# Six sandwich layers on 8 cores: values projected once per tile and spread by DMA copies, feed-forward chunks of two tiles across layer ends

**Profiler page.** One profiled execution on the slowest core, in us unless ns is written; L12 is line 12 of the kernel. 1 busy time (PEld: TensorE's weight loads), 2 busy tenths in 40 slices (PEclk: granted clock), 3 DMA queues, 4 the chain that ended last, 5 costly groups with the idle time before them and its releaser, 6 DMA issues. The chain is left out here.

```text
span 712.7 us, 19638 instructions; the slowest of 8 cores (700.4 to 712.7 us)
## 1 busy us (share of the span) xinstructions
PE 631.9 (89%) x6948; PEld 525.9 (74%) x6948; DVE 618.7 (87%) x2538; ACT 577.0 (81%) x1761; POOL 535.3 (75%) x593
## 2 busy tenths in 40 slices
PE   5568999999999999889989889989889989899984
PEld 5346788888777778677878777878677878778863
DVE  3687999888999988899988999998999998989845
ACT  1336788888988979888979888989888989999981
POOL 1457898688779878779878779878779877779621
PEclk9756888888999999999999999999999999999995
DMA  6520200100121100111100111100110000000000
GB/s 179 155 56 2 53 24 1 46 1 2 34 45 33 46 2 2 34 32 46 46 2 2 35 31 47 41 7 3 35 31 3 1 3 1 3 1 2 3 1 19
DMA packets 31446, 19.82 MB, mean 28 GB/s; under 512 B 10358, under 2 KB 30452, under 8 KB 31348
## 3 DMA queue, kind: packets, MB, share of 16 engines
q1 hardware_dynamic: 31348, 18.56, 9.6%
HBM read 18.23 MB, written 0.33 MB: 26 GB/s over the span
## 5 line engine op out<-in xcount | busy, mean ns | idle before, releaser
L947 PE MATMUL bank<-wqkv_hi,xw 128*128 128x512 f32 x720 | 228.0, 359 | 48.9 <-DVE rot_memory L651 43.3
L876 ACT ACTIVATE probs<-scores,nbias,rnorm 128x96 f32<-128x96 f32 x480 | 218.2, 464 | 4.4 <-DVE nbias L603 4.0
L734 POOL TENSOR_TENSOR rnorm<-sumsq,half_neg 128x8 f32<-128x8 f32 x120 | 202.0, 1684 | 0.0
L947 PEld LDWEIGHTS bank<-wqkv_hi,xw 128*128 128x128 f32 x720 | 123.6, 179 | 82.2 <-issue 38.3
L712 POOL TENSOR_TENSOR probs<-probs,rsum 128x384 f32<-128x384 f32 x120 | 100.2, 835 | 97.3 <-DVE rsum L566 96.8
L827 ACT ACTIVATE square<-bank 128x512 f32<-128x512 f32 x120 | 71.5, 596 | 72.2 <-PE bank L947 71.6
L947 PE MATMUL bank<-wqkv_lo,xw 128*128 128x512 f32 x360 | 118.8, 330 | 0.0
L725 POOL TENSOR_TENSOR rot_memory<-rot_memory 128x256 f32<-128x256 f32 x120 | 91.1, 759 | 11.7 <-DVE rot_memory L651 11.7
L561 DVE TENSOR_REDUCE sumsq<-square 128x8 f32<-128x512 f32 x120 | 81.9, 683 | 16.2 <-ACT square L827 14.5
L876 ACT ACTIVATION_READ_ACCUMULATOR probs<-scores,nbias,rnorm 128x1 f32 x480 | 94.4, 197 | 0.0
L583 DVE CUSTOM_DVE_ANT_0 scores<-bank,masks 128x96 f32<-128x96 f32 x480 | 91.3, 244 | 0.7 <-PE bank L1062 0.7
(11 more groups left out here) (107 smaller groups left out, 1232.7 us busy)
## 6 DMA issues: line engine op xcount, KB each, us to landing
wqkv<-in_Wqkv SPq DMA_DIRECT2D x24, 384.0 KB, 4.1
wo<-in_Wo SPq DMA_DIRECT2D x6, 512.0 KB, 4.0
w<-in_W SPq DMA_DIRECT2D x6, 341.0 KB
w<-in_W SPq DMA_DIRECT2D x6, 128.0 KB
rotary_sb<-in_rotary SPq DMA_DIRECT2D x1, 640.0 KB, 5.8
resid<-in_x SPq DMA_DIRECT2D x2, 256.0 KB, 4.6
fcols<-in_b SPq DMA_DIRECT2D x30, 0.5 KB
out_x<-xn SPq DMA_DIRECT2D x2, 128.0 KB, 2.0
```

Source lines behind the costliest of these rows:

```text
L734: pool.tensor_tensor(rnorm[:, u % NORM_RING, :], sumsq[:, r, 1, :], half_neg[:, 0:2 * QH], ALU.pow).then_inc(rnorm_done, 1)
L876: last = act.activation(probs[:, u % PROB_RING, h, :], scores[:, u % SCORE_RING, h, :], ACT.Exp, bias=nbias[:, u % SCORE_RING, h:h + 1], s ...
L947: last = pe.matmul(dst, xw[:, g % 2, part, window], w[:, l % 2, j, columns].rearrange("p a n -> p (a n)"), start=(i == 0), stop=(i == 2))
```

**Old kernel.**

- time, median of 3 runs: 710.05 us (709.84 to 711.04)
- the profiled execution, slowest core: 712.7 us span (cores 700.4 to 712.7)
- TensorE busy: 631.9 us (89%), 6948 matmuls
- TensorE weight loads busy: 525.9 us (74%)
- VectorE busy: 618.7 us (87%), 2538 instructions
- ScalarE busy: 577.0 us (81%)
- GpSimd busy: 535.3 us (75%)
- granted clock, mean of die 0 / die 1: 0.941 / 0.965
- DMA: 19.82 MB, mean 28 GB/s

**Reference program.**

```python
def _L0_attn_ref(x, ...):                 # 32 heads of 4, no softmax
    q, k, v = split((x @ Wqkv_w.T + Wqkv_b).reshape(B, S, 3, H, Dh))
    ctx = einsum('bhts,bshd->bthd', einsum('bthd,bshd->bhts', q, k), v)
    ctx = group_norm_over_time(ctx) * gn_w + gn_b
    return ctx @ out_w.T + out_b

def attn_layer(x, Wqkv, qs, ksc, Wo):     # 16 heads of 64, windows of 32
    q, k, v = split(x @ Wqkv, 3)
    q, k = l2norm(q) * qs, l2norm(k) * ksc
    q, k = q * cos * scale + rotate_half(q) * sin * scale, k * cos / scale + rotate_half(k) * sin / scale
    out = local_attention(q, k, v)        # each query sees its own and the last 32 keys; softmax
    return out @ Wo

def ffn_layer(x, g, bln, W1, b1, W2, b2): # hidden 341
    a, gate = split((layernorm(x) * g + bln) @ W1 + b1, 2)
    return a * gelu(gate) @ W2 + b2

x = x + _layernorm(_L0_attn_ref(_layernorm(x), ...))
z = _layernorm(x)
for i in range(6):                        # x is (4, 1024, 128), float32
    z = attn_layer(shift_tokens(z), Wqkv[i], ...) + z
    z = ffn_layer(shift_tokens(z), ln_g[i], ...) + z
return x + _layernorm(z)
```

**Modification.** Values: a tile's 128 values are projected once, two slots later (`V_LAG` 2), by three matmuls into one half of the bank; ScalarE copies 128 x 256 to a ring `raw` of six; three DMA copies per unit, issued by the sync engine, put them where the two query groups read them (96 rows for the second group, 64 for the first, and the last 32 rows of the tile before, or zeros). The output matmuls wait for them. `xw` holds 128 columns instead of 160. The weight loads are issued between the copies. The rings of `vs` and `raw`, and the slots in which weights are rounded and split and tables made, differ with it.

Feed-forward: the 30 tiles of all layers form 15 chunks of two, eight slots apart; three of them hold tile 4 of one layer and tile 0 of the next, and run their weight-dependent steps in two pieces. The last chunk has two tiles, and uses the same banks as the others. The product with the seam column moves from GpSimd to VectorE. The closing normalisation takes tiles 0, 1-2 and 3-4.

```diff
-KW = WIN + P
-WINDOW_SLOTS = (3, 2, 3, 2, 2)
-K_LAG, QT_LAG, S_LAG, MAX_LAG, EXP_LAG, RSUM_LAG, PROBS_LAG, PT_LAG, O_LAG, OT_LAG, Y_LAG, YW_LAG = (
-    1, 2, 3, 4, 4, 5, 5, 6, 6, 7, 7, 8)
-V_RING, ROT_RING, NORM_RING, Q_RING, SCORE_RING, PROB_RING, PT_RING, O_RING = 7, 3, 5, 2, 2, 3, 2, 2
-CHUNKS = [range(0, 2), range(2, 4), range(4, 5)]
-NCH = len(CHUNKS)
-FT = max(len(c) for c in CHUNKS) * P
-FTT = FT // P
+WINDOW_SLOTS = (2, 3)
+K_LAG, V_LAG, QT_LAG, S_LAG, MAX_LAG, EXP_LAG, RSUM_LAG, PROBS_LAG, PT_LAG, O_LAG, OT_LAG, Y_LAG, YW_LAG = (
+    1, 2, 2, 3, 4, 4, 5, 5, 6, 6, 7, 7, 8)
+RAW_RING, V_RING, ROT_RING, NORM_RING, Q_RING, SCORE_RING, PROB_RING, PT_RING, O_RING = 6, 5, 3, 5, 2, 2, 3, 2, 2
+COPY_TURNS = 3
+FTT = 2
+FT = FTT * P
+CHUNKS = DEPTH * TILES // FTT
+assert CHUNKS * FTT == DEPTH * TILES
+RESULTS = [range(0, 1), range(1, 3), range(3, 5)]
...
+def chunk_of(g):
+    return g // FTT
+def chunk_pieces(f):
+    pieces = []
+    for i in range(FTT):
+        l, t = divmod(FTT * f + i, TILES)
+        if pieces and pieces[-1][0] == l:
+            pieces[-1][3] += P
+        else:
+            pieces.append([l, t * P, i * P, P])
+    return pieces
+def last_layer(f):
+    return chunk_pieces(f)[-1][0]
+def chunks_through(l):
+    return chunk_of(l * TILES + TILES - 1) + 1 if l >= 0 else 0
 def chunk_slot(f):
-    l, c = divmod(f, NCH)
-    return l * UL + (CHUNKS[c][-1] + 1) * QUADS - 1 + (Y_LAG if f == DEPTH * NCH - 1 else YW_LAG)
-CHUNK_AT = {chunk_slot(f): f for f in range(DEPTH * NCH)}
+    return (FTT * f + FTT) * QUADS - 1 + (Y_LAG if f == CHUNKS - 1 else YW_LAG)
+CHUNK_AT = {chunk_slot(f): f for f in range(CHUNKS)}
...
 RESULT_SLOTS = {stage: [UNITS + n for n in slots] for stage, slots in (
-    ("straighten", (4, 7, 11)), ("transpose", (5, 8, 11)), ("stats", (7, 8, 12)), ("sum", (8, 8, 12)))}
+    ("straighten", (2, 5, 11)), ("transpose", (3, 6, 11)), ("stats", (4, 7, 12)), ("sum", (5, 7, 12)))}
...
+        raw_memory = sb("raw_memory", [P, RAW_RING * QC])
+        assert RAW_RING * QC >= S
+        raw = raw_memory[:].rearrange("p (r c) -> p r c", r=RAW_RING)
+        xnT = raw_memory[:, 0:S]
...
-        xw = sb("xw", [P, 2, 2, KW], F32R)
+        xw = sb("xw", [P, 2, 2, P], F32R)
...
+        ROUND_SLOTS = ((2, 2, 2, 2, 9, 10, 10, 10, 17, 18, 18, 18), (5, 6, 6, 6, 6, 6, 13, 14, 14, 14, 14, 14))
+        SPLIT_SLOTS = ((2, 2, 2, 2, 10, 10, 10, 10, 18, 18, 18, 18), (6, 6, 6, 6, 6, 7, 14, 14, 14, 14, 14, 15))
+        W1_SLOTS = ((2, 10), (5, 6))
+        TABLE_SLOTS = ((9, 10, 10, 17, 18), (13, 13, 14, 14, 15))
...
+            def copy_values(u):
+                t, r = u % UL // QUADS, u % V_RING
+                done, _ = copied(u)
+                sp.wait_ge(v_kept, u + 1)
+                sp.dma_start(vs[0:GK, r, 1, :], raw[GQ - WIN:P, u % RAW_RING, :]).then_inc(done, 16)
+                sp.dma_start(vs[WIN:GK, r, 0, :], raw[0:GQ, u % RAW_RING, :]).then_inc(done, 16)
+                if t > 0:
+                    sp.dma_start(vs[0:WIN, r, 0, :], raw[P - WIN:P, (u - QUADS) % RAW_RING, :]).then_inc(done, 16)
+                else:
+                    sp.dma_start(vs[0:WIN, r, 0, :].rearrange("p (j c n) -> p j c n", j=QUADS, c=2),
+                                 k_sb[0:WIN, :, :, 0:WIN]).then_inc(done, 16)
+            load_quads(0)
+            load_attention(0)
+            load_feed_forward(0)
+            sp.wait_ge(memory_set, NSET)
+            for u in range(UNITS):
+                copy_values(u)
+                l, m = u // UL + 1, u % UL
+                if l < DEPTH:
+                    if m == 0:
+                        load_quads(l)
+                    if m == ATTENTION_AT:
+                        load_attention(l)
+                    if m == FEED_FORWARD_AT:
+                        load_feed_forward(l)
...
-                columns = X[:, t * P:t * P + KW]
+                columns = X[:, WIN + t * P:WIN + (t + 1) * P]
...
+                for l, _, a, n in chunk_pieces(f):
+                    last = dve.scalar_tensor_tensor(out=hidden[0:cn, k, a:a + n], in0=value[:, a:a + n],
+                                                    scalar=fcols[0:cn, l % 2, 3 + k:4 + k],
+                                                    in1=gate[0:cn, k, a:a + n], op0=ALU.add, op1=ALU.mult)
+                last.then_inc(hid_done, 1)
...
+                if g % TILES == 0:
+                    dve.wait_ge(y_written, g + 1)
+                    column = Y[:, SEAM:SEAM + 1]
+                    dve.tensor_tensor(column, column, seam[:], ALU.mult).then_inc(y_seam, 1)
...
+                if (u := unit(n, V_LAG)) is not None:
                     act.wait_ge(v_done, u + 1)
-                    act.activation(vs[:, u % V_RING].rearrange("p g c -> p (g c)"), VP_PS[0:GK, :],
-                                   ACT.Copy).then_inc(v_kept, 1)
+                    if u >= RAW_RING - QUADS:
+                        act.wait_ge(*copied(u - (RAW_RING - QUADS)))
+                    act.activation(raw[:, u % RAW_RING, :], VP_PS[:, 0:QC], ACT.Copy).then_inc(v_kept, 1)
...
+                for l, _, a, w in chunk_pieces(f):
+                    last = act.activation(gate[0:cn, k, a:a + w], src[:, a:a + w], ACT.Gelu,
+                                          bias=fcols[0:cn, l % 2, 3 + CH + k:4 + CH + k])
+                last.then_inc(gelu_done, 1)
...
+                    for l, _, a, n in chunk_pieces(f):
+                        for i, (w, side) in enumerate(((w1_hi, fxn_hi), (w1_lo, fxn_hi), (w1_hi, fxn_lo))):
+                            last = pe.matmul(dst[0:cn, a:a + n], w[:, l % 2, c:c + cn], side[:, a:a + n],
+                                             start=(i == 0), stop=(i == 2))
...
-                    for g in range(2):
-                        last = split_product(VP_PS[0:GK, g * QC:(g + 1) * QC], u // QUADS,
-                                             slice(g * GQ, g * GQ + GK), l, j, slice(2, 3))
-                    last.then_inc(v_done, 1)
+                    split_product(VP_PS[:, 0:QC], u // QUADS, l, j, slice(2, 3)).then_inc(v_done, 1)
...
+                    pe.wait_ge(*copied(u))
```

More of the change, by code:

```diff
@@ L193, in kernel_program @@
         attn_in = sems("attn_in_even attn_in_odd")
+        v_copied = [sem(f"v_copied_turn{i}") for i in range(COPY_TURNS)]
         tables_set, w_high, w_split, xw_high, xw_ready, w1_high, w1_split = sems(
@@ L218, in kernel_program @@
         WARM_UP = 10
+        ATTENTION_AT, FEED_FORWARD_AT = 6, 15
         PIECES = QUADS * 3
[L221 to L225, removed]
+        ROUND_SLOTS = ((2, 2, 2, 2, 9, 10, 10, 10, 17, 18, 18, 18), (5, 6, 6, 6, 6, 6, 13, 14, 14, 14, 14, 14))
+        SPLIT_SLOTS = ((2, 2, 2, 2, 10, 10, 10, 10, 18, 18, 18, 18), (6, 6, 6, 6, 6, 7, 14, 14, 14, 14, 14, 15))
+        W1_SLOTS = ((2, 10), (5, 6))
+        TABLE_SLOTS = ((9, 10, 10, 17, 18), (13, 13, 14, 14, 15))
         SCALAR_O = (0, 1, 2)
         def pieces(n, slots):
-            return [divmod(i, 3) for i, slot in enumerate(slots) if slot == n % UL]
+            return [divmod(i, 3) for i, slot in enumerate(slots[n // UL % 2]) if slot == n % UL]
         def wait(eng, semaphore, count):
@@ L259, in result @@
             return next((c for c, slot in enumerate(RESULT_SLOTS[stage]) if slot == n), None)
-        def f_ps(f):
-            return F_PS if f < DEPTH * NCH - 1 else S_PS
         def squares_first(n):
             return chunk(n, 4) is not None
-        def chunk_columns(f):
-            tiles = CHUNKS[f % NCH]
-            return tiles[0] * P, len(tiles)
         LN_CALLS = {"x": 0, ("out", 0): 2, ("x1", 0): 3, ("out", 1): 4, ("x1", 1): 5} | {
-            ("final", c): 6 + c for c in range(NCH)}
+            ("final", c): 6 + c for c in range(len(RESULTS))}
         WHOLE = [range(0, 4), range(4, ALL_TILES)]
@@ L303, in _, with load_quads @@
                 sp.dma_start(dst, src).then_inc(consts_in, 16)
-            for l in range(DEPTH):
+            def load_quads(l):
                 for j in range(QUADS):
@@ L336, in _ @@
                                      col(b1[l, side * HID + c0:side * HID + c0 + cn])).then_inc(ffn_in, 16)
-            for c, tiles in enumerate(CHUNKS):
+            def copy_values(u):
[23 more added lines that the diff above has]
+                        load_feed_forward(l)
+            for c, tiles in enumerate(RESULTS):
                 sp.wait_ge(z_out, c + 1)
@@ L482, in stats @@
             def stats(f):
-                _, tiles = chunk_columns(f)
                 dve.wait_ge(ft_done, f + 1)
-                for i in range(tiles):
-                    last = dve.bn_stats(fstat[:, i, :], f_ps(f)[0][:, i * P:(i + 1) * P])
+                for i in range(FTT):
+                    last = dve.bn_stats(fstat[:, i, :], F_PS[0][:, i * P:(i + 1) * P])
                 last.then_inc(fstat_done, 1)
                 dve.wait_ge(fstat_done, f + 1)
-                for i in range(tiles):
+                for i in range(FTT):
```

(96 more changed lines are left out.)

55 lines of the change are left out of this document (24 added, 31 removed).

**Predicted.** Once TensorE and ScalarE were relieved, VectorE alone was to set the pace between 80 and 670 us. The sum was 710 - 25 (VectorE's higher share) + 2 (tail) = 687 us, range 669 to 704.

**Outcome.** The kernel now needs 5.3% more time.

The changed kernel takes 748.05 us (747.82 to 748.74) against 710.05 us (709.84 to 711.04): ratio 1.0533, 95% interval 1.0518 to 1.0548. It is slower by 38 us; forecast was 687 us, range 669 to 704.

The account below looks back on a forecast made before the run.

Parts of the forecast that it names:

- the copies: Value path: the 360 copies lie on idle queues, with four slots of about 5 us between keeping a value and reading it.
- Its strongest case against itself: Copies queued behind a layer's 1.5 MB of weights come late, ScalarE stalls on its ring, clock drops follow: 716 us; slower 0.07.
- the step that VectorE's share of the time rises from 0.915 to 0.95: Between 80 and 670 us: about 537 us of VectorE work takes 565 us instead of 590, 25 us less.
- TensorE's saving: Value projection: 360 matmuls of 256 columns instead of 720, half of 118.7 + 69.7 us, about 94 us less.
- ScalarE's copies: Copy out of the bank: 256 columns instead of 512 per unit, 386 ns against 587, 24 us less.
- its table loads: ScalarE: three fewer chunks save about three pairs of table loads, 8 us.
- VectorE's busy time: VectorE loses almost nothing: narrower windows (about 2.5 us) and small statistics, against six seam products.
- the last chunk of two tiles: Tail of the kernel: a last chunk of two tiles instead of one, 1 to 2 us more.
- clock drops: TensorE's clock stood at 0.50 for some 3 us after idling near 1.5 us; more waiting per slot may bring this oftener.
- The chunks across layers: Feed-forward: matmuls stay the same pieces; three fewer chunks save table loads, and only the tail gets longer, 1 to 2 us.

**Why the prediction was wrong.**

**The main cause: the weight loads came late.** The change puts the copies of every unit and the weight loads into one stream of SyncE, and asks for a layer's projection weights behind the copies of unit 0 of the layer before it. Those copies wait until the values are kept, two slots later; VectorE rounds the weights in that same slot in every second layer. It stood still 6.63 us for one such load and 28.6 us in all for weights and scales. With nothing changed but the place of the loads (a layer's projection weights asked for three units earlier, at unit 17 of two layers before, scales at unit 4 instead of 6) the changed kernel took 723.3 us instead of 748.05: 25 of the 38 us. The main stretch, from VectorE's first rotation to its last, was then 623.5 us, against 623.3 in the kernel before and 651.3 in the changed one, and VectorE waited for no DMA in it. The prediction looked at the copies (are the queues free, is a copy there when it is read?) and found them harmless, which they were: a late copy held ScalarE for 0.2 us. It did not ask what stands behind a wait in the same issuing stream, and so put the late loads at nothing. Its strongest case against itself had the order reversed: copies queued behind loads. The Trainium skill, "DMA: Bandwidth & Descriptors", section "Anatomy of one DMA — SWDGE (gpsimd) path", says that the DMA engines themselves wait on no semaphore, and that any wait is done by the issuing sequencer before dispatch. The trace agrees: four loads are issued from 270.30 us on, directly behind copies that had waited for ScalarE, and VectorE stands still from 270.34 us.

**The gain: relieving TensorE and ScalarE brought nothing, net.** The prediction's sum took 25 us from the step that VectorE's share of the time rises from 0.915 to 0.95 once TensorE and ScalarE are relieved. That step failed: in the changed kernel the share fell to 0.873, and with the relief taken by itself it rose only to 0.922. That relief (the kernel before, with half the value matmuls and half the copy out of the bank, the second group reading the first's values) gave 710.14 against 710.4 us, ratio 0.9996 (0.9984 to 1.0008). TensorE's freed time turned into waiting for VectorE's rotation: 77.9 us ahead of the query-key projection instead of 43.3. On each of the eight cores the slots in which the clock fell and the two behind each became 4.2 to 7.5 us longer in all, and the others 2.4 to 5.3 us shorter. Two engines at the same share of 0.92 looked like two limits of the same kind; they were not. TensorE waits for VectorE to read one bank, and the value matmuls lie inside that wait. What VectorE's remaining idle time is made of is a round of short steps: projection, squares on ScalarE, sum, rotation, projection. A 0.42 us sum taken out of that round shortened the shortest slots from 4.11 to 3.90 us, and, together with the halved values, took 706.6 us instead of 710.1. So the round sets the plain slots, but it explains few of the microseconds; in the slots with feed-forward steps VectorE's order of work may count, and how much of each slot is order and how much amount was not separated.

**The mis-sized terms.** TensorE's saving was put at 94 us, half of the old value matmuls. By the same rows it was 75 us (188.4 to 113.6): a matmul of 128 x 256 took 347 ns where the 96 x 256 one took 309 ns, at a lower mean clock. And such rows are no measure of what the engine gets back, because its matmuls overlap: all rows of matmuls of the kernel before come to 891 us, the engine's busy time to 631.9. The busy time (median of the eight cores) fell from 614.8 to 604.3 us in the changed kernel, and to 588.0 with half the value matmuls alone. ScalarE's copies fell by 25.5 us, as forecast (24), its table loads by 5.1 us (42.3 to 37.2) and not by 8. VectorE's busy time fell from 618.7 to 608.5 us, which the prediction had as next to nothing. That is not less work in its list, which has 2547 instructions instead of 2538: it hangs on where the weight work stands: with the chunks and the old value path VectorE was busy 607.1 us with that work gathered and 628.4 us with it spread. It did not make the main stretch with early loads shorter than before.

**The end.** The prediction gave the last chunk of two tiles 1 to 2 us. From the last rotation to the end the kernel takes 48.7 us instead of 40.4. By the traces, 5 us of that lie ahead of the last write of Y (21.7 us before, 26.7 after on most cores): the next-to-last chunk now runs amid the draining attention, where ScalarE loads the table for its gelu and then the one for the exponentials again. ScalarE's timeline of the kernel after:

```profile
704.66 1.28 ACT L861 ACT_TABLE_LOAD   x1
...
709.40 1.28 ACT L930 ACT_TABLE_LOAD   x1
```

The other 2.5 to 4 us lie in the last chunk. The downward product took 1.65 us for one tile and takes 2.93 us for two, at clock 0.50 both times (TensorE's timelines, the kernel before first):

```profile
704.88 1.65 PE L1002 MATMUL bank<-hidden,w 128*128 128x128 f32 x6 [1.08 <-DVE hidden L509]
```

```profile
735.53 2.93 PE L1051 MATMUL bank<-hidden,w 128*128 128x256 f32 x6 [1.08 <-DVE hidden L564]
```

That split of the end is read from the traces and not tried by a run.

**The clock.** The prediction named clock drops as what works against it, rightly, but gave them no term in its sum. The mean granted clock of a core (median of the eight) is 0.907 instead of 0.962, and 0.50 in the ten microseconds behind the long stall. A drop can cost time though TensorE has to wait in the same slot, as the query-key projection lies in the round: with half the value matmuls gone, one slot took 4.79 us at a mean clock of 0.64 where it took 4.11 us at 1.00 before, its first matmul 0.77 instead of 0.47 us, and VectorE waited 0.73 us for the squares of its result. With the loads early the clock of the changed kernel is still only 0.918, at a main stretch as long as before; what the drops cost there was not separated from what the change gains.

**The chunks across layers** were taken as neutral but for the end. By themselves (with the values as before, but with the weight work, the seam product and the closing normalisation placed as in the changed kernel) they make the kernel 725.2 us, 15 us more: some 8 behind the last rotation and 5 in the main stretch. The guess that the gathered weight work was to blame was wrong: with that work spread over the slots as before it took 737.8 us, and VectorE was busy 628.4 us with the instructions that took 607.1 us gathered. A lower clock goes with a longer time among the cores of one execution: with the chunks and the old value path, one core had five clock drops between 80 and 680 us and took 708.8 us, the other seven had eight to eleven and took 716.3 to 722.4 us. How much of the 5 us that is, and why five chunks in two layers cost no less than six, stays open.

**What to carry to other kernels.**

When a change adds waiting transfers to an engine's issue stream, list everything behind them in that stream and ask when each load was issued before, when it is issued now, and when it is used: a queue that is idle by its share says nothing about that. When two engines stand at the same high share, look at what each waits for before counting a saving on one of them: work that stands beside a wait for the other engine is worth little, and the longer wait can be followed by a lower clock that takes the rest back. Take a saving from the engine's busy time, not from rows whose instructions overlap. Leaving the work out for one run, as with half of the value matmuls here, prices such a saving before it is built.

**What was not expected of the hardware.**

360 copies from SBUF to SBUF, 24 MB over the span, raised the DMA share from 0.07 to 0.21 and landed in 1.9 to 2.4 us at the median; the loads of projection weights took longer, 6.5 us instead of 4.1. Four of these were issued together and shared the queues with the copies, so that figure is not one of a single load.

Removing TensorE work can lower its clock, and the clock can take back what the removal gains. With half the value matmuls and half the copy out of the bank gone, and nothing else changed, the mean granted clock (median of the eight cores) was 0.939 instead of 0.962, at the same time of 710 us.

The same 2547 instructions kept VectorE busy 607.1 or 628.4 us, by the slots in which the weight work stood.
